# Scaling the self heads' input from the fused sum, and moving the rotary set-up forward, in a two-lane four-block kernel

### Which function is being tuned?

```
L0:  memory = ctx @ W_mem.T;  attn = softmax(x @ memory.T / 16);  c = attn @ memory
     gate = sigmoid([x, c] @ W_gate.T + b);  fused = x + gate * c
     x = fused * rsqrt(mean(fused^2) + 1e-6) * w0
L1:  n = x * rsqrt(mean(x^2) + 1e-6) * w1
     q, k, v = split(where(vm, n @ v_qkv, n @ l_qkv))          # 16 heads of 16
     q, k = rotary(q), rotary(k)                               # cos, sin [position]
     x = x + dense(causal_attention(q, k, v))
     x = x + cross_attention(rms_norm(x), ctx)                 # 16 heads of 8
     x = x + two-expert SwiGLU MLP(rms_norm(x))
L2:  x = x + tanh(g) * attention(layernorm(x), ctx)            # 16 heads of 64
     x = x + tanh(g) * gelu MLP(layernorm(x))
L3:  as L0, with weights of its own
```

### What does the change do?

For the first pair of norms, the second norm's scale is taken from the fused sum f directly. With m1 = mean(f^2) and m2 = mean(f^2 w0^2), the input of the self heads is

```diff
-(K_IDENT, K_ONES, K_ROT, K_IOTA, K_EPS, K_SUM16, K_SUM8, K_END) = columns(P, P, P, 1, 2, 48, 56)
+(K_IDENT, K_ONES, K_ROT, K_IOTA, K_EPS, K_SUM16, K_SUM8, K_END) = columns(P, P, P, 1, 3, 48, 56)
...
 ORDER = {
     "PE": [
-        0, 1, 2, 1, 1, 1, 4, 3, 1, 1, 1, 2, 2, 1, 2, 1, 1, 1, 1, 7, 5, 1, 2, 3, 1, 2, 1, 2, 2, 2, 1, 1, 1,
+        0, 1, 2, 1, 1, 1, 2, 3, 2, 1, 1, 2, 4, 2, 3, 8, 5, 1, 2, 1, 1, 5, 1, 3, 1, 1, 1, 1, 2, 1, 2, 3, 2,
...
# SP
             sequence(B, 0)
+            sp.dma_start(ffn_w[:, T_END:T_END + S].bitcast(I32), pos_d.rearrange("a s -> (a s)").partition_broadcast(P))\
+                .then_inc(pos_in.sem, 16)
             gate_weights()
-            sp.dma_start(ffn_w[:, T_END:T_END + S].bitcast(I32), pos_d.rearrange("a s -> (a s)").partition_broadcast(P))\
-                .then_inc(trig_in.sem, 16)
...
# PE
             def rotary_tables(L):
-                pe.wait_ge(trig_in.sem, 32)
+                pe.wait_ge(trig_in.sem, 16)
...
-                        last = mm(L.half(0, half), ffn_w[:, table + c * P:table + (c + 1) * P],
+                        last = mm(L.half(3, half), ffn_w[:, table + c * P:table + (c + 1) * P],
                                   onehot[:, c * S:(c + 1) * S], start=(c == 0), stop=(c == ST - 1))
-                last.then_inc(trig_done.sem, 1)
-                yield
+                    last.then_inc(trig_done.sem, 1)
+                    yield
...
+                def sum_squares_of_both(L):
+                    pe.wait_ge(*L.sq_ready.at(it, 1))
+                    for half in range(2):
+                        for c in range(DC):
+                            by = ones if half else norm_pair[:, c:c + 1].to_broadcast([P, P])
+                            last = mm(L.half(2 - half, 0), by, L.chunk(L.sq, c), start=(c == 0), stop=(c == DC - 1))
+                        last.then_inc(L.sumsq_done.sem, 1)
+                        yield
...
                     for m in range(4):
+                        if m == 2:
+                            pe.wait_ge(*L.rstd_ready.at(it, 2))
...
-                yield from sum_squares(L, 0)
                 if it == 0 and L.t == 0:
                     yield from rotary_tables(L)
-                yield from sum_squares(L, 1)
+                yield from sum_squares_of_both(L)
...
# ACT
+                scale = L.recip if n == 1 else L.rstd
...
                     yield from gm_exp(L, g)
+                    if it == 0 and g == 0 and L.t == 0:
+                        yield from fast_tables()
...
                 yield from rstd(L, 0)
+                yield from rstd(L, 1)
                 if it == 0 and L.t == 0:
                     yield from rotary_tables(L)
-                yield from rstd(L, 1)
...
# DVE
+            tt(norm_pair[:, DC:2 * DC], fused_w, self_w, ALU.mult)
+            step.done(tt(norm_pair[:, 0:DC], fused_w, fused_w, ALU.mult))
+            ts(norm_pair[:, 0:DC], norm_pair[:, 0:DC], 1e-6, None, ALU.add)
...
-                    step.done(tt(L.xl[:], L.xl[:], x[:], ALU.add))
-                    yield from square(L, L.xl)
+                    if g:
+                        step.done(tt(L.xl[:], L.xl[:], x[:], ALU.add))
+                        yield from square(L, L.xl)
+                    else:
+                        step.done(tt(L.x[:], L.xl[:], x[:], ALU.add))
+                        tt(L.sq[:], L.x[:], L.x[:], ALU.mult).then_inc(L.sq_ready.sem, 1)
+                        yield
...
-                yield from gated_memory(0)
                 if L.t == 0 and it == 0:
                     yield from rotary_onehot()
-                yield from normalise(L, 0, L.xl, L.x, "L0_xattn_norm_w")
-                dve.wait_ge(*L.normed.at(it, 1))
-                yield from square(L, L.x)
+                yield from gated_memory(0)
                 dve.wait_ge(L.out_in_dram.sem, it * 16 + 16)
-                yield from normalise(L, 1, L.x, L.xn, "L1_xattn_ln_in_w")
+                yield from normalise(L, 0, L.x, L.xn, None)
                 yield from split(L, 1, L.xn[:])
+                yield from normalise(L, 1, L.x, L.x, "L0_xattn_norm_w")
```

45 lines of the change are left out of this document (29 added, 16 removed), and 43 rows, old and new, of the table ORDER.

### What did one profiled run look like?

One profiled execution on the slowest core, in us unless ns is written; L12 is line 12 of the kernel. 1 busy time (PEld: TensorE's weight loads), 2 busy tenths in 40 slices (PEclk: granted clock), 3 DMA queues, 4 the chain that ended last, 5 costly groups with the idle time before them and its releaser, 6 DMA issues.

```text
span 771.0 us, 13189 instructions
## 1 busy us (share of the span) xinstructions
PE 682.8 (89%) x5498; PEld 535.8 (69%) x5498; DVE 407.3 (53%) x814; ACT 353.6 (46%) x711; POOL 107.2 (14%) x140
## 2 busy tenths in 40 slices
PE   6698798887999999999977979978899999999996
PEld 5486675556889677679854867745488966776894
DVE  1837815836755464443358385375556656452425
ACT  3503263374561647555254224524664325665534
POOL 0100000273000113310001000005610002333000
PEclk9889999598999999999997979986899999999999
DMA  7042000020204000040410020000220220000000
GB/s 288 27 177 83 2 2 28 1 77 1 76 1 164 1 1 2 1 159 26 162 43 1 0 82 3 1 28 2 76 76 1 79 86 1 2 1 1 1 1 27
DMA packets 6842, 34.54 MB, mean 45 GB/s; under 512 B 1536, under 2 KB 3072, under 8 KB 5248
## 3 DMA queue, kind: packets, MB, share of 16 engines
q1 hardware_dynamic: 5344, 26.85, 9.4%
q10 hardware_dynamic: 1440, 6.86, 2.4%
HBM read 32.66 MB, written 1.05 MB: 44 GB/s over the span
## 4 chain that ended last, share of the span: by engine, by line
PE 73%; DVE 18%; ACT 6%; issue 1%; DMA 1%; SPq 0%; DVEq 0%; ACTq 0%
PE ps_B L721 5%; PE ps_A L936 4%; PE ps_B L936 4%; PE ps_A L721 3%; PE ps_A L899 3%; PE ps_B L899 3%; PE ps_A L1013 2%; PE ps_A L734 2%; PE ps_B L734 2%; PE ps_B L1013 2%; PE ps_B L1063 2%; PE ps_A L1051 2%; PE ps_A L1063 2%; PE ps_B L1051 2%; PE ps_B L1092 2%; PE ps_A L1092 2%
## 5 line engine op out<-in xcount | busy, mean ns | idle before, releaser
L1694 DVE TENSOR_REDUCE max_A<-ps_A 128x2 f32<-128x512 f32 x64 | 40.2, 683 | 20.1 <-PE ps_A L862 12.2
L561 POOL TENSOR_TENSOR xv_A<-big_A 128x256 f32<-128x256 f32 x24 | 17.5, 738 | 223.8 <-ACT big_A L1366 116.5
L561 POOL TENSOR_TENSOR xv_B<-big_B 128x256 f32<-128x256 f32 x24 | 18.5, 777 | 215.1 <-ACT big_B L1370 114.9
L1694 DVE TENSOR_REDUCE max_B<-ps_B 128x2 f32<-128x512 f32 x64 | 39.8, 683 | 16.3 <-PE ps_B L862 10.2
L1185 ACT ACT_TABLE_LOAD x31 | 39.8, 1283 | 0.6
L721 PE MATMUL ps_B<-q_B,kz_B 128*128 128x256 f32 x264 | 36.1, 301 | 3.2 <-DVE q_B L1585 3.2
L721 PE MATMUL ps_A<-q_A,kz_A 128*128 128x256 f32 x264 | 36.4, 297 | 2.6 <-DVE q_A L1585 2.0
L899 PE MATMUL ps_A<-q_A,kz_A 64*128 64x256 f32 (+1 forms) x320 | 32.4, 310 | 6.7 <-ACT big_A L1370 3.2
L721 PEld LDWEIGHTS ps_B<-q_B,kz_B 128*128 128x128 f32 x264 | 34.9, 207 | 4.4 <-DVE q_B L1585 3.4
L721 PEld LDWEIGHTS ps_A<-q_A,kz_A 128*128 128x128 f32 x264 | 34.2, 199 | 4.4 <-DVE q_A L1585 2.2
L899 PE MATMUL ps_B<-q_B,kz_B 64*128 64x256 f32 (+1 forms) x320 | 33.3, 316 | 4.2 <-ACT big_B L1370 3.8
(11 more groups left out here) (394 smaller groups left out, 1659.7 us busy)
## 6 DMA issues: line engine op xcount, KB each, us to landing
ffn_w<-in_l1m SPq DMA_DIRECT2D x2, 3072.0 KB, 10.6
ffn_w<-in_l2f SPq DMA_DIRECT2D x2, 3072.0 KB, 10.6
attn_w<-in_l1a SPq DMA_DIRECT2D x2, 2048.0 KB, 9.6
v_B<-in_l1d ACTq DMA_DIRECT2D x2, 1408.0 KB, 5.9
v_A<-in_l1d ACTq DMA_DIRECT2D x2, 1408.0 KB, 6.5
attn_w<-in_l2q SPq DMA_DIRECT2D x2, 1024.0 KB, 4.9
attn_w<-in_l2q SPq DMA_DIRECT2D x4, 512.0 KB, 4.6
v_A<-in_gm SPq DMA_DIRECT2D x2, 512.0 KB, 4.8
```

Of the source, the lines that this page charges most:

```text
L561: nc.gpsimd.tensor_tensor(L.key_sums(a, i), p[:, 0:S], p[:, S:2 * S], ALU.add)\
L1694: last = nc.vector.tensor_reduce(mx[:, :, h], L.ps[:, h % 4, :].rearrange("p (q k) -> p q k", q=ST), AX.X, ALU.max)
```

### How fast was the old version?

| what | value |
|---|---|
| median of 3 runs | 773.86 us (772.83 to 776.07) |
| the profiled execution | 772.78 us |
| its span | 771.0 us, 13189 instructions |
| mean granted TensorE clock | 0.937 of 2.4 GHz |
| busy: PE, PEld | 682.8 us (89%), 535.8 us (69%) |
| busy: DVE, ACT, POOL | 407.3 us (53%), 353.6 us (46%), 107.2 us (14%) |
| DMA | 34.54 MB, mean 45 GB/s |
| ACT table loads | 31, of 1283 ns |

### What was predicted before the run?

TensorE, busy 89% of the span, was taken as the bound, with gains where it idles or runs at its lower clock. Gains of 5.9 + 1.3 + 3.7 + 1.2 = 12.1 us gave 761.8 us, range 753 to 770.

### Faster or slower?

New time over old: 0.9705, so faster.

The changed kernel takes 751.26 us in the median (750.52 to 751.68), the kernel before 773.56 in the same set: ratio 0.9705 [0.9682, 0.9729]. The forecast was 761.8 with a range of 753 to 770. The profiled execution spans 749.9 us, 21.1 less than before. Where medians and ratios are given together, the ratios leave out one execution each of two later kernels, oldrot (757.22) and best (757.04), which took over 1.5% longer than the fastest of the same kernel.

A forecast was written before the change was run, and what follows sets the result against it.

The forecast's parts named there:

- First start: Start of the first pass: lane B's first projection at 33.5 instead of 39.42, gaining 5.9 us, plus 1.3 from the clock.
- what is late next: First start: after the shorter norm chain, TensorE's own queue is the next limit, not lane B's norm and split (30.6 to 31.5).
- a mixture of the levels: First start: sums priced between high and low clock, blocks of four at 1.0 to 1.8 us; half the 2.6 us clock loss recovered.
- both starts stay at the high level: Rival: gaps filled, so starts at 31.6 and 415.6 and all clock loss recovered; 755.8 us, chance 0.20.
- sixteen products: Projections: the second scale's wait before the third block is hidden behind these, 3.4 us, so it costs nothing.
- Rotary and one-hot: First start: one-hot moved early to about 13.5 us at price 0.7, hidden; rotary products moved among the sums to fill TensorE's gap.
- now stand in the gap after which the level fell: First start: rotary products fill the gap before the projections, the reason for taking 33.5, nearer the fast end.
- Second start: Start of the second pass: lane A's projections at 416.4 instead of 420.05, gaining 3.7 us (2.9 to 4.5), nothing for the clock.
- The list: New order of pieces behind both starts, priced from the old second pass: 1.2 us gained in all, bounds 7.7 either way.
- The difference of 7.7 has shrunk to 4.4 by then; I take half of that, 2.2: First pass: the new order's gain, 7.7 us at the output projection, 4.4 by the last FFN's end, taken as 2.2.
- a loss of 1.0: Second pass's tail, last FFN product to last norm: 2.8 us longer in the new list, most given back, 1.0 counted.
- The rival in which it starves TensorE: Cross blocks: pieces waiting for maxima hold up the other lane, doubling TensorE's idle time there; 790 us, chance 0.06.

The follow-up runs named there:

- oldrot: The changed kernel with the rotary set-up put back late (one-hot behind lane A's squares, rotary products behind lane A's sums); measured no slower than the changed kernel.
- best: The changed kernel with late rotary set-up, the old list after the second pass's experts, and 15 products filling gaps before the second start; 749.87 us.
- after2: The changed kernel again, unedited, run in a later set beside three variants; its profiled second start took 41.4 us, against 44.0 in the first profile.

### Why was the prediction wrong?

*First start: right mechanism, a little short.* The forecast had lane B's first projection at 33.5, within 31.6 to 36; it came at 32.20. That it fell within is partly luck, for the launch itself moves by 2 us: in after2, the same program, it came at 30.41. From the end of lane B's squares the forecast was 33.5 - 26.55 = 6.95 and the profiles have 6.07. The sums of four took 1.0 as at the high level, POOL's clears cost the norms nothing (0.88 beside one), and the "what is late next" was indeed TensorE's own queue. It assumed a mixture of the levels; with no gap left the clock never fell, as in the rival "both starts stay at the high level". 7.2 + 2.1 us came instead of 5.9 + 1.3. (The "sixteen products" ahead of the third block are sixteen instructions, eight products; the 3.4 us stand for those, and the block began 3.46 behind the first.)

*Rotary and one-hot: credited with too much.* The one-hot costs 0.35 twice, as taken, and beside a clear 1.975, as said. But the rotary products that "now stand in the gap after which the level fell" are not what holds the level: in oldrot they stand behind the sums, the clock is 1.00 all the same, and only 1.3 us are lost.

*Second start: 3.7 forecast, 2.3 + 2.1 measured,* in another execution 4.9 + 2.1. Two errors meet here. The ladder itself was sized too long: from lane A's squares to its projections 416.4 - 410.22 = 6.2 were forecast and both profiles have 4.0, because lane A's scale is ready 2.2 us behind its squares instead of 3.3 (the table load ends at 399.09, ahead of the sum), and lane B's squares follow lane A's by 2.1 instead of 3.3. And the squares were taken to stand still, but come later behind the last FFN product, 36.5 us before and 37.4 or 40.0 after; the 2.6 between the two are the clock, which fell in one execution and not in the other.

*The list: here the prediction failed.* The step was "The difference of 7.7 has shrunk to 4.4 by then; I take half of that, 2.2". The rows of before that priced it showed the order of the new list already at work in the old second pass, and 7.7 us at the self output projection; by the same cut it is now 73.6 us in the first pass of before and 97.59 - 32.20 = 65.4 in that of after, 8.2. Of these 2.1 are the projections', and by the end of the last FFN product all 8.2 are still there (334.3 and 326.1): nothing shrank. Two halvings of a measured price, one by the trace and one by caution, left 2.2 where 4.1 + 2.0 were measured. The second pass was put at a loss of 1.0, by its tail alone: the tail did lose 2.7, but self and cross 2 gained 3.6 and experts to FFN 0.6, where nothing was counted. So the list, put at 1.2 in all, brought 7.6 by the stages that it rearranges; by the medians it is worth 5.8 with the old head and some 10 with the new. The working's own bounds for it, 7.7 either way, would have held that, but the range of the sum did not. The rival in which it starves TensorE had the sign wrong: idle time fell in both stages (21.5 to 18.5, 20.9 to 18.2), and that is 5.7 of the 7.7 us that these two gained.

*The sum assumed that terms add.* Head and list apart give 12.2 and 5.8, together 22.3. Why they give more together stays open.

### What carries over to other kernels?

When a change brings a new order of the work along, price it from a stretch of the old trace that already has that order, and take the price whole; look whether one lane's scores stand in TensorE's queue ahead of what the other lane needs next. Compare stages over several executions before explaining a difference, since here one stage with the same pieces in the same order varied by 5.4 us with the clock. Before crediting a moved step, ask what it is worth once the other edits are in: the products moved ahead of the sums were worth some 6 us without the fused sum and 1.3 with it. Short idle times of TensorE cost more than their length where the clock fell behind them (2.6 us at the second start); work that is thrown away could hold it up where it fitted the gap, and cost as much as it gave where it didn't.

### What did the runs show of the hardware?

One program with the same gaps kept the high level in one execution and lost it in another, 2.6 us apart; over twelve profiles with such gaps it was six and six. The length of self and cross 2, with the same pieces in the same order and 20.5 to 21.0 us of idle time, was 110.3, 112.8 and 115.7 us at a granted clock of 0.88, 0.86 and 0.82. Fifteen thrown-away products of 0.43 us in three gaps of 4.7 us together held the level there and left the start at 43.6 us; eight held it too, and it took 41.4. A stationary operand that reads one column over and over costs no more than a plain one (1.02 against 1.03 us for four). DVE's comparison of 128 x 256 takes 0.35 us, and 1.975 beside a clear by POOL, in a second kernel too.
